# Order of the first loads, and new places for the side work, in a fused attention and mixture-of-experts kernel

## What was changed

The pieces of GpSimd's statistics are named in two parts, the value transfer `first_n` moves behind the first loads of ra and rb, `load_rb(sp, 1, ...)` moves ahead of `load_x(1)` and `store_weights(1)`, the first two value products come behind the first level unit, and many entries of the tables get other places. The diff, cut to its core (the tables are shown by those of their entries that change most or are spoken of):

```diff
-Q_AT = {7: 0, 20: 1}
-V_AT = {8: 0, 22: 1, 37: 2, 44: 3}
+Q_AT = {8: 0, 20: 1}
+V_AT = {8: 0, 25: 1, 35: 2, 45: 3}
...
-V_LOW = {15: 0, 32: 1, 41: 2, 52: 3}
+V_LOW = {15: 0, 32: 1, 41: 2, 51: 3}
...
 PE_MORE:
-  205: [('H', 1)], 244: [('H', 4)], 278: [('H', 7)], 286: [('H', 8)], 301: [('H', 9)],
-  318: [('H', 12), ('H', 11)], 326: [('H', 13)], 353: [('H', 14)], 369: [('H', 15)]
+  214: [('H', 1)], 241: [('H', 4)], 282: [('H', 7)], 294: [('H', 8)], 305: [('H', 9)],
+  318: [('H', 11)], 322: [('H', 12)], 329: [('H', 13)], 349: [('H', 14)], 357: [('H', 15)]
 DVE_MORE:
-  20: [('t_stat', 3)], 96: [('stat2', 2)], 97: [('stat2', 3)], 124: [('t_low', 1)],
-  208: [('log', 0)], 209: [('log', 1)], 212: [('up', 1)], 221: [('decay', 0)],
-  225: [('l_low', 0), ('up', 2)], 277: [('up', 7)], 296: [('up', 8)], 352: [('up', 14)], 376: [('up', 15)]
+  13: [..., ('t_stat', 3)], 97: [('stat2', 3)], 100: [('stat2', 2)], 132: [('x_low', 0), ('t_low', 1)],
+  208: [('log', 0)], 209: [('log', 1)], 221: [('decay', 0)], 224: [('up', 1)],
+  225: [('l_low', 0), ('up', 2)], 284: [('up', 7)], 304: [('up', 8)], 349: [('up', 14)], 364: [('up', 15)]
 ACT_MORE:
-  52: [('t_apply', 2)], 140: [('abs', 0), ('num', 0)], 145: [('exp', 0)], 170: [('ln', 0)], 220: [('l_high', 0)]
+  74: [..., ('t_apply', 2)], 140: [('num', 0)], 148: [('abs', 0)], 152: [('exp', 0)], 172: [('ln', 0)], 214: [('l_high', 0)]
 POOL_MORE:
-  25: [('t_dev', 0)], 36: [('dev1', 0)], 44: [('apply1', 1)], 45: [('apply1', 0)], 69: [('scale', 1)],
-  89: [('dev2', 0)], 113: [('apply2', 3)], 369: [('total', 1)], 376: [('base', 1)]
+  25: [('t_dev', 0), ('t_dev', 1)], 36: [('dev1', 0), ('dev1', 1)], 37: [('apply1', 0)], 44: [('apply1', 1)], 72: [('scale', 1)],
+  89: [('dev2', 0), ('dev2', 1)], 124: [('apply2', 3)], 373: [('total', 1)], 381: [('base', 1)]
...
@@ -561,18 +562,18 @@
                 store_el_part(sp, 0, 1)
-                sp.wait_ge(s_hi, 2)
-                sp.wait_ge(s_lo, 2)
-                first_n()
                 sp.wait_ge(t["stored"], EL)
                 sp.wait_ge(zeroed, 4)
                 load_ra(sp, 0, range(TA // 2))
                 load_rb(sp, 0, range(HALF_B, TB))
+                sp.wait_ge(s_hi, 2)
+                sp.wait_ge(s_lo, 2)
+                first_n()
                 load_ra(sp, 1, range(TA))
+                load_rb(sp, 1, range(TB))
                 load_x(1)
                 store_weights(1)
                 sp.wait_ge(s_mst, 16)
-                load_rb(sp, 1, range(TB))
                 load_m(2)
...
@@ -1633,14 +1637,14 @@
                 keep_busy(s_ps[:, 1, :], 7)
-                for u in range(2):
-                    value(0, u)
                 for u in range(NU):
                     unit(0, u)
                     if u == 0:
+                        for k in range(2):
+                            value(0, k)
                         turn_expert_weights()
-                    if u < 2:
-                        value(0, u + 2)
+                    if u in (1, 2):
+                        value(0, u + 1)
```

More of the change, by code:

```diff
@@ L172 @@
 U_AT = {0: 0, 3: 1, 5: 2, 7: 3, 10: 4}
-Q_AT = {7: 0, 20: 1}
-V_AT = {8: 0, 22: 1, 37: 2, 44: 3}
+Q_AT = {8: 0, 20: 1}
+V_AT = {8: 0, 25: 1, 35: 2, 45: 3}
 Q_OUT = {10: 0, 23: 1}
 V_HIGH = {7: 0, 28: 1, 35: 2, 44: 3}
-V_LOW = {15: 0, 32: 1, 41: 2, 52: 3}
+V_LOW = {15: 0, 32: 1, 41: 2, 51: 3}
 PE_MORE = {10: [('Y', 0)], 24: [('Y', 1)], 74: [('T', 0)], 88: [('Z', 0)], 104: [('T', 1)], 122: [('X', 0)],
[4 rows of a table removed]
[L185 to L189, removed]
-            192: [('softplus', 1), ('guard', 0)], 201: [('sums', 0)], 208: [('log', 0)], 209: [('log', 1)],
[4 rows of a table removed]
@@ L195 @@
[L195 to L202, removed]
[4 rows of a table added]
@@ new lines @@
+DVE_MORE = {13: [('t_stat', 2), ('t_stat', 1), ('t_stat', 0), ('t_stat', 3)], 21: [('o', 1)], 32: [('stat1', 1)],
+            40: [('stat1', 2), ('stat1', 0)], 48: [('stat1', 3)], 77: [('t_low', 0)],
+            92: [('z', 0), ('stat2', 0), ('stat2', 1)], 97: [('stat2', 3)], 100: [('stat2', 2)],
+            132: [('x_low', 0), ('t_low', 1)], 137: [('x_low', 1)], 140: [('gate', 0)], 141: [('z', 1)],
+            152: [('gate', 1)], 172: [('gate', 2)], 180: [('gate', 3)], 181: [('up', 0)], 189: [('softplus', 0)],
+            192: [('softplus', 1), ('guard', 0)], 201: [('sums', 0)], 208: [('log', 0)], 209: [('log', 1)],
[4 rows of a table added]
@@ new lines @@
+ACT_MORE = {9: [('y', 0)], 24: [('y', 1)], 48: [('t_apply', 3)], 49: [('t_apply', 1)], 69: [('t_apply', 0)],
+            74: [('t_high', 0), ('t_apply', 2)], 114: [('apply2', 0)], 118: [('t_high', 1)], 120: [('x_high', 0)],
+            124: [('apply2', 2)], 126: [('x_high', 1)], 140: [('num', 0)], 148: [('abs', 0)], 152: [('exp', 0)],
+            172: [('ln', 0)], 189: [('lnl', 0)], 214: [('l_high', 0)], 237: [('l_high', 1)]}
+POOL_MORE = {25: [('t_dev', 0), ('t_dev', 1)], 32: [('xb', 0)], 36: [('dev1', 0), ('dev1', 1)], 37: [('apply1', 0)],
+             44: [('apply1', 1)], 52: [('apply1', 2)], 65: [('xb', 1), ('apply1', 3), ('scale', 0)],
+             72: [('scale', 1)], 77: [('add', 0)], 81: [('add', 1)], 89: [('dev2', 0), ('dev2', 1)],
+             101: [('apply2', 1)], 124: [('apply2', 3)], 273: [('total', 0)], 321: [('base', 0)],
+             373: [('total', 1)], 381: [('base', 1)]}
@@ L698, in more @@
                     for kind, i in POOL_MORE.get(place, ()):
-                        if kind == "t_dev" and b + 1 < B:
+                        if kind == "t_dev" and i == 0 and b + 1 < B:
                             pool_mean_var(pool, b + 1, t_st, t_mv, t_ve, t["st"], t["mv"], t["ve"])
+                        if kind == "t_dev" and i == 1 and b + 1 < B:
                             token_deviation(b + 1)
@@ L703, in more @@
                             token_apply(pool, b + 1, 2 * i)
-                        if kind == "dev1" and b:
+                        if kind == "dev1" and i == 0 and b:
                             pool_mean_var(pool, b - 1, e_st1, e_mv1, e_ve1, e["st1"], e["mv1"], e["ve1"])
+                        if kind == "dev1" and i == 1 and b:
                             first_deviation(b - 1, None)
@@ L716, in more @@
                             shifted_x(b - 1, i)
-                        if kind == "dev2" and b:
+                        if kind == "dev2" and i == 0 and b:
                             pool_mean_var(pool, b - 1, e_st2, e_mv2, e_ve2, e["st2"], e["mv2"], e["ve2"])
+                        if kind == "dev2" and i == 1 and b:
                             second_deviation(b - 1, None)
```

## What the kernel has to compute

```python
x = x + attention(layernorm(x))         # 8 heads of width 128
x = x + experts(layernorm(x))           # 8 experts, the best 2 of each token

# attention, for each head
q, k, v = x @ Wq.T, x @ Wk.T, x @ Wv.T
G = cumsum(-softplus(x @ Wg.T + bg))
lam = softplus(x @ Wdl.T + Lparam)      # one weight per level of the distance t - s
A = (q @ k.T) * scale * exp(G_t - G_s) * lam[t, level(t - s)]     # for s <= t
out = layernorm((A @ v) @ Wo.T + x) * ln_g + ln_b

# experts
gate = softmax(x @ Wg + bg); keep the top 2, divide by their sum
out = sum over e of gate_e * (x @ We[e].T + be[e])
```

## The kernel as it stood

| what | value |
|---|---|
| time, median of 3 runs | 1462.64 us (1460.75 to 1463.16) |
| the profiled execution's own time | 1460.58 us |
| its span | 1458.8 us |
| TensorE busy | 1390.9 us, 95% of the span |
| ScalarE busy | 1157.7 us, 79% |
| VectorE busy | 1041.8 us, 71% |
| GpSimd busy | 933.1 us, 64% |
| TensorE busy in 40 to 60 us | 16.23 us |
| TensorE busy in 245 to 420 us | 169.95 of 175.00 us |
| TensorE busy in 1400 to 1459 us | 48.18 of 59.00 us |
| TensorE's mean granted clock, 70 to 1400 us | 1.00 of full speed |
| one operation of an `up` piece (L1202, VectorE) | 342 ns in the mean |

### One profiled run, no edit

How to read it: one execution, slowest core, us unless ns; L and a number is a source line. 1 busy time by engine, 2 the same in 40 slices (tenths; PEclk the granted TensorE clock), 3 DMA queues, 4 the chain that set the end, 5 groups by cost and what they waited for, 6 DMA issues and landing times.

```text
span 1458.8 us, 30735 instructions
## 1 busy us (share of the span) xinstructions
PE 1390.9 (95%) x10478; PEld 1166.3 (80%) x10478; DVE 1041.8 (71%) x2445; ACT 1157.7 (79%) x3412; POOL 933.1 (64%) x1018
## 2 busy tenths in 40 slices
PE   5899999999999999999999999999999999999997
PEld 5687888878878788887888788887887878878875
DVE  4767666797767877687766976668776796667667
ACT  3789888887889778897788877889778987877742
POOL 2355569655696567955588556974569655696573
PEclk9999999999999999999999999999999999999998
DMA  5311111111211122011121011110211011111100
GB/s 190 72 18 18 31 19 32 18 23 40 40 9 17 24 40 40 18 11 38 25 40 14 17 34 23 39 18 18 45 24 23 17 24 26 39 18 19 24 8 15
DMA packets 256342, 44.05 MB, mean 30 GB/s; under 512 B 197960, under 2 KB 254522, under 8 KB 256058
## 3 DMA queue, kind: packets, MB, share of 16 engines
q1 hardware_dynamic: 253980, 41.69, 15.1%
q10 hardware_dynamic: 2206, 0.40, 0.2%
HBM read 32.31 MB, written 9.18 MB: 28 GB/s over the span
## 4 chain that ended last, share of the span: by engine, by line
PE 56%; POOL 18%; DVE 11%; ACT 9%; issue 3%; SPq 1%; DMA 0%; ACTq 0%; POOLq 0%; DVEq 0%
PE o_ps L1429 15%; POOL a_lo L615 9%; PE l_ps L1366 7%; PE s_ps L1345 5%; PE s_ps L1347 5%; PE s_ps L1346 5%; ACT w_all L769 5%; PE aux L1345 4%; PE aux L1347 4%; PE aux L1346 4%; DVE a_all L988 3%; ACT a_hi L791 2%; DVE z L1064 2%; POOL late L640 2%; POOL e_rs L621 2%
## 5 line engine op out<-in xcount | busy, mean ns | idle before, releaser
L615 POOL TENSOR_TENSOR a_lo<-a_all,a_hi 128x512 fp32r<-128x512 f32 (+2 forms) x640 | 719.4, 1139 | 476.8 <-ACT a_hi L791 474.6
L769 ACT ACTIVATE w_all<-l_ps,bias 128x128 f32<-128x128 f32 x2287 | 624.4, 388 | 22.5 <-PE l_ps L1366 21.0
L988 DVE TENSOR_TENSOR a_all<-s_ps,w_all 128x512 f32<-128x512 f32 (+3 forms) x768 | 419.7, 553 | 259.7 <-PE s_ps L1347 219.5
L791 ACT ACTIVATE a_hi<-a_all 128x512 fp32r<-128x512 f32 (+2 forms) x640 | 359.7, 595 | 196.1 <-DVE a_all L988 194.9
L1429 PE MATMUL o_ps<-a_hi,v_all 128*128 128x512 f32 (+2 forms) x1280 | 463.4, 367 | 11.1 <-POOL a_lo L615 11.1
L1429 PEld LDWEIGHTS o_ps<-a_hi,v_all 128*128 128x128 f32 x1280 | 240.8, 188 | 49.0 <-POOL a_lo L615 11.8
L1345 PE MATMUL s_ps<-q_hi,xt_hi 128*128 128x512 f32 (+2 forms) x640 | 258.6, 404 | 7.8 <-DVE a_all L988 7.0
L1347 PE MATMUL s_ps<-q_hi,xt_lo 128*128 128x512 f32 (+2 forms) x640 | 230.9, 361 | 0.0
L1346 PE MATMUL s_ps<-q_lo,xt_hi 128*128 128x512 f32 (+2 forms) x640 | 230.5, 360 | 0.0
L1429 PE MATMUL o_ps<-a_lo,v_all 128*128 128x512 f32 (+2 forms) x640 | 229.5, 359 | 0.0
L1366 PE MATMUL l_ps<-rb,mask 96*128 96x64 f16 (+1 forms) x1774 | 143.9, 221 | 11.4 <-ACT w_all L769 11.2
(11 more groups left out here) (234 smaller groups left out, 2118.7 us busy)
## 6 DMA issues: line engine op xcount, KB each, us to landing
rb<-eb_scratch SPq DMA_DIRECT2D x1016, 0.8 KB
ra<-ea_scratch SPq DMA_DIRECT2D x508, 4.0 KB, 2.0
mt<-m_scratch SPq DMA_DIRECT2D x62, 128.0 KB, 2.1
nt<-n_scratch SPq DMA_DIRECT2D x62, 128.0 KB, 2.6
tx<-in_L_attn_x SPq DMA_DIRECT2D x9, 512.0 KB, 4.2
out<-late SPq DMA_DIRECT2D x15, 256.0 KB, 2.8
late<-in_L_attn_x SPq DMA_DIRECT2D x7, 512.0 KB, 4.2
ea_scratch<-tx SPq DMA_DIRECT2D x15, 128.0 KB
```

The source lines that it names most:

```text
L615: pool.tensor_tensor(a_lo[r][:, 0:t1 - t0], a[r][:, 0:t1 - t0], a_hi[r][:, 0:t1 - t0].bitcast(F32), ALU.subtract).then_inc(a_lo_done, 1)
L769: last = act.activation(w[k][:, W_AT[j] + dd, :].rearrange("p (f c) -> p f c", f=2), l_tiles[:, :, :, i - i0], ACT.Exp, bias=bias[b % 2][: ...
L791: act.activation(a_hi[r][:, 0:t1 - t0], a[r][:, 0:t1 - t0], ACT.Copy).then_inc(a_hi_done, 1)
L988: dve.tensor_tensor(a[(n * NG + g) % NA][:, 0:t1 - t0], s_ps[:, g % 2, 0:t1 - t0], w[n % 2][:, at:at + (t1 - t0) // P, :].rearrange("p i n ...
```

## A guess before measuring

The prediction took TensorE to bound the kernel and summed 1462.6 us, plus 2.7 us net start-up loss, minus 6.3 us gained in the batches, to 1459.0 us, range 1449.0 to 1467.0 us.

## Measured

New time over old: 1.0076, so slower.

The changed kernel takes 1472.99 us (median of 4 runs, 1472.63 to 1473.73), the kernel before 1462.24 us (median of 4 runs, 1460.75 to 1463.16: the three of the table above and one more). The ratio is 1.0076, with a 95% interval of 1.0063 to 1.0088: slower by 10.75 us.

A forecast was written before the change was run, and what follows sets the result against it.

The forecast's parts named there:

- Zero for all other moves: Steady part: apply1, ln and the late H pieces shift work among full engines; counted 0, with some 5 us doubt either way.
- The slip of the start-up: Start-up: ra and rb issued ahead of the value transfer make VectorE's chain slip by 3.8 us; net start-up loss 2.7 us.
- What the early rb gives back: Start-up: TensorE's 1.64 us wait for rb of the second head goes, though only in part, leaving 2.7 us net loss.
- The gain from moving up(1): Each batch: TensorE's 1.03 us wait behind up(1), moved twelve places on, is cured; 0.9 us in seven batches, 6.3 us gained.
- splitting GpSimd's statistics: Steady part, GpSimd: naming the statistics in two parts changes nothing, as both pieces stand at one place.

## Review

### Why the prediction was wrong

The forecast was 1459.0 us, 3.6 us faster; the change made the kernel 10.75 us slower. The main cause is the new places of the side work (the tables), which add 8.5 us by themselves (1469.05 against 1460.59 us); the new start adds 4.1 us by itself (1464.71 us). Part of both is TensorE's clock, which fell to half in stretches that the forecast did not have.

**Zero for all other moves: the step that failed.** I wrote that apply1, ln and the late H pieces (expert matmuls) shift work among full engines, and counted nothing, with 5 us of doubt. I had not followed the places of the second norm, the one ahead of the experts. GpSimd's last piece of that norm moved from place 113 to 124. In an engine that had no break there, it came to stand behind one more remainder of 1.26 us (GpSimd's part of the attention product, what the rounding left). VectorE's rounding remainder of the next batch's input, xt_lo, moved from 124 to 132. Both have to be done before TensorE's matmuls that turn the second half of the normed input (the second X piece, at place 134), which then waited 0.43 us in each of seven batches. With those two places and that of one statistics piece put back, the kernel took 1468.82 instead of 1472.99 us. Its six full batches were 4.8 us shorter in the profile, 2.5 us of it because two stretches at half clock were gone and 2.3 us beside that; in the three batches that nothing else disturbed a batch went from 175.15 to 174.47 us. With xt_lo alone put back the time stayed (1473.15 us), as the X piece then waited for GpSimd. So about half of what the tables cost (4.2 of 8.5 us) is shown to come from the places of the second norm, the clock that follows them included.

**The slip of the start-up: right, though its parts missed.** I had worked out that the value transfer, issued behind the loads of the level rows ra and rb, would hold up VectorE's chain by 3.8 us. VectorE's first product with the weights came at 59.06 and not at 55.15 us, 3.9 us later. That the two agree is partly luck. The transfer was issued at 42.28 and taken up at 45.71 us, 0.6 us earlier than I had said, and the first value product took 1.66 us where I had put 1 us, because TensorE was at half clock from 39.71 to 49.95 us; at the full clock six such matmuls took 0.96 us. I had also put all of the slip down to the transfer. A kernel with the new start but the value transfer issued first still took 2.1 us more than before, since the level unit (the matmuls on ra and rb) ahead of the value products waited 5.36 us for its own transfer. Both moves put something that arrives late ahead of the one product that VectorE needs.

**What the early rb gives back: wrong.** I took 1.1 us of the slip as regained, because TensorE's wait of 1.64 us for rb would go. It went, but the same matmul then waited 1.05 us for ScalarE's weights, as those stand behind the same late first product. Batch 1 starts 4.01 us late, and the start-up change alone costs 4.1 us at the end. A wait that ends after the delayed chain is no reserve against the delay.

**The gain from moving up(1): mechanism right, size wrong, and drowned.** up(1) is VectorE's work on one expert product, four operations. I counted 0.9 us in each of seven batches for the wait of 1.03 us behind it, 6.3 us in all. The wait went, but with that pair of places moved alone a batch without a stretch at half clock took 173.75 us against 174.11, so 0.36 us and not 0.9. TensorE's piece that feeds up(1) had to move as well. It had filled a wait for ScalarE, which grew by 0.4 us. And up(1) now held one of the two halves of the buffer aux past the piece that turns the level logarithms (EL), which therefore waited for the other half: 0.2 us there, and 0.7 us in the changed kernel with all its other moves. The time of the kernel with that pair alone, 1461.82 against 1460.92 us, was no better than before; in its runs the mean granted clock went down to 0.988, and the three runs at 0.988 to 0.990 were the slowest by 2.3 us or more.

**The clock: not in the sum at all.** In the changed kernel's profile three of the six full batches (1 to 6 of the eight) hold a stretch of 3.4 us at half clock, each with 1.25 us on the batch's length (176.39 against 175.15), 3.75 us of the 12.7 us between the two spans. The profile of before has none there. In all eight profiles ten full batches hold such a stretch, and each begins 62.6 to 63.5 us into its batch, while the piece with the gate's logits runs (16 matmuls of 16 and 8 columns) or at most 0.3 us behind it. The kernel before has the same piece at the same place and kept its clock. What tips it is not settled: in full batches two kernels with the old tables had none (before, and with the value transfer first) and two had one (with up(1) moved, and with the new start), and those with the new tables had one to three, by one profile each. That the new waits make it more frequent fits these numbers, but is argued and not shown. The new start goes with one of its own: all four profiles with the whole new start have a stretch 75 to 77 us into batch 0, and the other four have none there. TensorE waits 1.8 to 2.0 us shortly before it, but the kernel before waits 1.79 us at the same place and kept its clock.

**What stays open.** The tables cost some 1.05 us in each of six full batches, 6.3 us, beside the clock. Putting back the second norm's places took off 0.68 us in three of them, but 2.3 us in all six. The rest is not divided among the other moves: the EL piece's wait of 0.7 us and the 0.6 us more for ScalarE's weights stand against what up(1) gained. In batch 0 the tables alone added 1.9 us, with a stretch at half clock in it, which was not looked into further. I had also said that splitting GpSimd's statistics changes nothing, as both pieces stand at one place. That follows from the program, where they still run one behind the other; it was not run by itself.

### What to carry to other kernels

Before a transfer or a product is moved up, find which product the busiest chain of the start takes first, and look at all that now stands ahead of it, on the engine that issues the transfers and on TensorE. When a piece moves to cure a wait, its producer and the buffer that it holds move with it: sum what they had filled and what they now block before counting the wait as gained. And a list of moved pieces cannot be counted as zero because each is small: follow those that feed TensorE on an engine that has no idle time in that stretch, for the trace names only the last of several late producers, and with one of them put right the wait stays.

### What the runs showed of the hardware

The granted clock fell to half for 3.4 us while TensorE was not idle. Its timeline in the changed kernel across the fall at 278.6 us:

```profile
278.55 0.28 PE L1521 MATMUL aux<-fwg,x2t 128*128 128x16 f32 x1
278.68 0.36 PE L1522 MATMUL aux<-fwg,x2t 128*128 128x8 f32 x1
278.90 0.77 PE L1349 MATMUL s_ps<-q_hi,xt_hi 128*128 128x512 f32 x1
279.47 0.63 PE L1350 MATMUL s_ps<-q_lo,xt_hi 128*128 128x512 f32 x1
279.90 0.63 PE L1351 MATMUL s_ps<-q_hi,xt_lo 128*128 128x512 f32 x1
```

Matmuls of 512 columns start 0.43 us apart here, against 0.23 us at the full clock (444.36 and 444.59 us in the same trace). The 3.4 us ahead of the fall show TensorE busy for 3.40 us. They held mostly narrow matmuls, of 104 columns and then of 16 and 8, and the last wait that its timeline names, 0.43 us for GpSimd, had ended at 273.50 us. The same pieces ran in batch 2 from 451.5 to 454.9 us, again with TensorE busy for 3.40 us, and the clock stayed at 1.00, so what the engine did just ahead does not by itself tell whether the clock falls. The Trainium skill, "TensorE: Matmul & The Clock Gate", section "HAM oscillation — how this bites in real kernels", tells of a kernel whose clock fell again and again in its waits for transfers between bursts of matmuls. The start-up here agrees with that: TensorE waited 3.98 us for ra and 3.51 us for the value transfer, and its clock fell at 39.71 us, in the first of these waits, and stayed at half until 49.95 us. Ahead of the fall at 278.6 us no such wait stood, and the measurement decides: a busy time of 100% in the profile does not keep the clock up.

How often the clock falls differs from run to run of one kernel. The kernel with up(1) moved alone took 1459.83 to 1465.83 us in ten runs, with a mean granted clock of 0.994 in the fastest and 0.988 to 0.990 in the three slowest.
